# VectorE's second group of scans and maxima spread over step 0, and LoRA's second split put ahead of two fold sums

### What does this kernel compute?

```python
def reference(x, ptype, cat, expert, zX, zY, zR, ...):
    # 1: masked softmax pooling of each token over prefix, suffix or all others
    scores = tanh(x @ W1 + b1) @ v
    p = softmax(where(mask(ptype), scores[:, None, :], NEG_INF))
    x = x + (p @ x) / cnt[..., None]
    # 2: linear layer of the element's category
    x = x + x @ W[cat] + b[cat]
    # 3: feed-forward, 256 -> 1024 -> 256, with a common LoRA and one of the element's expert
    hid = relu(x @ wi.T + 2 * (lora_common_wi + lora_expert_wi))
    x = x + hid @ wo.T + 2 * (lora_common_wo + lora_expert_wo)
    # 4: Laplacian along channels and tokens, and a logistic reaction
    return x + zX * lap_x(x) + zY * lap_y(x) + zR * x * (1 - x)
```

### What does the change do?

In step 0 alone, ScalarE makes the third hidden chunk's high part ahead of the high parts of folds 6 and 7. VectorE runs the first scan and that chunk's low part ahead of the sums of folds 6 and 7, the second scan between `split_carry` and `split_p`, and the joining and block maxima ahead of `split_hidden(b, 5)`. In every step but the last, `split_lora(n, 1)` goes ahead of `add_w(n, 0)` and `add_w(n, 1)`. No instruction is added or taken out, and the lists of the other engines stay as they were.

```diff
 # ScalarE, step
+                if first:
+                    relu_hidden(b, 2)
                 split_w(b, 6)
                 split_w(b, 7)
...
-                relu_hidden(b, 2)
                 if not first:
+                    relu_hidden(b, 2)
                     linear(b - 1)
                 round_carry(n)
                 exps(n)
 # VectorE, step
                     split_lora(n, 0)
                     fill_rows(m3)
+                    scan_before(1)
+                    split_hidden(b, 2)
                 add_w(b, 6)
                 add_w(b, 7)
...
-                split_hidden(b, 2)
+                if not first:
+                    split_hidden(b, 2)
                 split_carry(n)
+                if first:
+                    scan_behind(1)
                 split_p(n)
                 split_hidden(b, 3)
+                split_lora(n, 1)
                 add_w(n, 0)
                 add_w(n, 1)
-                split_lora(n, 1)
                 split_hidden(b, 4)
                 finish_x1(n, 0)
                 add_w(n, 2)
                 add_w(n, 3)
                 if first:
-                    scan_before(1)
+                    join_maxima(1)
+                    block_maxima(1)
                 split_hidden(b, 5)
                 finish_x1(n, 1)
-                if first:
-                    scan_behind(1)
-                    join_maxima(1)
-                    block_maxima(1)
-                else:
+                if not first:
                     quadratic(b - 1)
                 split_hidden(b, 6)
                 split_x1(n)
```

### What does the profiler show before the change?

One profiled execution on the slowest core, in us unless ns is written; L12 is line 12 of the kernel. 1 busy time (PEld: TensorE's weight loads), 2 busy tenths in 40 slices (PEclk: granted clock), 3 DMA queues, 4 the chain that ended last, 5 costly groups with the idle time before them and its releaser, 6 DMA issues.

```text
span 294.2 us, 4999 instructions
## 1 busy us (share of the span) xinstructions
PE 279.8 (95%) x1365; PEld 214.9 (73%) x1365; DVE 219.7 (75%) x357; ACT 170.9 (58%) x300; POOL 190.3 (65%) x159
## 2 busy tenths in 40 slices
PE   8988998997998999999999999999999999999995
PEld 3436576775786887788788878787878877888772
DVE  1759846994669796888778795979597968874565
ACT  2266676552775657755693569457765676455212
POOL 1414295558369945995499738993699459935802
PEclk9999999997999999999999999999999999999999
DMA  7999420150121413061216031412223130012012
GB/s 251 239 414 375 118 46 3 24 136 0 45 64 48 115 74 96 12 163 68 75 38 160 0 137 41 108 52 107 72 70 91 74 107 0 0 75 71 0 71 74
DMA packets 15687, 27.32 MB, mean 93 GB/s; under 512 B 4676, under 2 KB 9284, under 8 KB 15414
## 3 DMA queue, kind: packets, MB, share of 16 engines
q1 hardware_dynamic: 14804, 26.82, 30.6%
q10 hardware_dynamic: 866, 0.29, 0.4%
HBM read 19.23 MB, written 4.19 MB: 80 GB/s over the span
## 4 chain that ended last, share of the span: by engine, by line
PE 71%; DVE 13%; issue 8%; ACT 6%; DVEq 0%; ACTq 0%
PE rb L334 8%; PE rb L336 7%; PE rb L335 7%; PE ob L334 7%; PE ob L335 7%; PE ob L336 7%; PE xb L334 4%; PE xb L335 3%; PE xb L336 3%; DVE la L1009 3%; DVE lb L1009 3%; DVE w_sum L1032 3%; PE tb L491 3%; PE tb L457 2%; PE ob L546 2%
## 5 line engine op out<-in xcount | busy, mean ns | idle before, releaser
L1038 DVE SCALAR_TENSOR_TENSOR hid_lo<-rb,hid_hi 128x512 fp32r<-128x512 f32 x64 | 43.9, 685 | 33.3 <-ACT hid_hi L733 33.2
L1210 POOL TENSOR_TENSOR wo_lo<-w_sum,wo_hi 128x512 fp32r<-128x512 f32 x32 | 41.8, 1326 | 35.6 <-ACT wo_hi L740 35.6
L733 ACT ACTIVATE hid_hi<-rb 128x512 fp32r<-128x512 f32 x64 | 38.0, 594 | 45.0 <-PE rb L336 45.0
L1210 POOL TENSOR_TENSOR wi_lo<-w_sum,wi_hi 128x512 fp32r<-128x512 f32 x32 | 41.2, 1308 | 33.3 <-ACT wi_hi L740 33.3
L334 PE MATMUL ob<-hid_hi,wo_hi 128*128 128x512 f32 x128 | 52.1, 407 | 1.2 <-DVE hid_lo L1038 1.0
L334 PE MATMUL rb<-x_hi,wi_hi 128*128 128x512 f32 x128 | 50.6, 395 | 0.0
L335 PE MATMUL ob<-hid_lo,wo_hi 128*128 128x512 f32 x128 | 50.1, 392 | 0.0
L336 PE MATMUL ob<-hid_hi,wo_lo 128*128 128x512 f32 x128 | 50.0, 391 | 0.0
L336 PE MATMUL rb<-x_hi,wi_lo 128*128 128x512 f32 x128 | 49.9, 390 | 0.0
L335 PE MATMUL rb<-x_lo,wi_hi 128*128 128x512 f32 x128 | 49.9, 390 | 0.0
L334 PEld LDWEIGHTS ob<-hid_hi,wo_hi 128*128 128x128 f32 x128 | 24.1, 188 | 7.3 <-issue 2.6
(11 more groups left out here) (169 smaller groups left out, 570.3 us busy)
## 6 DMA issues: line engine op xcount, KB each, us to landing
scratch<-xT_dram SPq DMA_DIRECT2D x8, 512.0 KB, 8.5
xn<-xn_dram SPq DMA_DIRECT2D x8, 512.0 KB, 5.6
out_dram<-scratch SPq DMA_DIRECT2D x7, 512.0 KB, 2.6
x_next<-x SPq DMA_DIRECT2D x14, 224.0 KB, 2.5
la_raw<-la_expert_dram SPq DMA_DIRECT2D x8, 320.0 KB, 4.2
lb_raw<-lb_expert_dram SPq DMA_DIRECT2D x8, 320.0 KB, 5.0
wc_raw<-wc_dram SPq DMA_DIRECT2D x8, 256.0 KB, 2.6
wi<-wi_dram SPq DMA_DIRECT2D x1, 1024.0 KB, 10.8
```

The costliest lines, as they stand in the source:

```text
L733: act.activation(hid_hi[:, k % 2, :], rb[k % 2][:, :], ACT.Relu).then_inc(s["hid_hi_done"], 1)
L1038: v.scalar_tensor_tensor(out=hid_lo[:, k % 2, :], in0=rb[k % 2][:, :], scalar=0.0, in1=hid_hi[:, k % 2, :].bitcast(F32), op0=ALU.max, op1= ...
L1210: pool.tensor_tensor(wfold(FOLDS[i], "lo"), w_sum[:, i % WS, :], wfold(FOLDS[i], "hi").bitcast(F32), ALU.subtract).then_inc(s["w_lo_done"], 1)
```

### How long did it take before?

| what | before |
|---|---|
| median of 3 runs | 296.86 us (296.43 to 297.18) |
| profiled execution, its own time | 296.04 us |
| its span, first to last instruction | 294.2 us |
| TensorE matmul busy | 279.8 us (95%) |
| VectorE busy | 219.7 us (75%) |
| ScalarE busy | 170.9 us (58%) |
| GpSimd busy | 190.3 us (65%) |
| mean granted TensorE clock | 0.993 |

### Faster or slower?

Change in run time: +2.2%.

| what | before | after |
|---|---|---|
| median | 296.64 us (295.51 to 297.18, 4 runs) | 302.98 us (302.52 to 304.10, 4 runs) |
| ratio to before | | 1.0224, 95% interval 1.0182 to 1.0266 |
| span of the profiled execution | 294.2 us | 301.0 us |
| mean granted TensorE clock in it | 0.993 | 0.994 |

The kernel is 2.2% slower; the forecast was 295.6 us.

The account below looks back on a forecast made before the run. TensorE was taken to bound the kernel, with the change acting where it waits for VectorE. Step 0 saves about 1.3 us (2.5 saved, 1.2 given back), other steps zero: 296.86 - 1.3 = 295.6 us, range 293.8 to 297.2.

Parts of the forecast that it names:

- the new order was counted at zero: Steps after step 0: TensorE's 3.4 us wait for LoRA's second split mostly moves to the sums; zero, 0.1 us either way each.
- the prediction's own counter-case: VectorE waits for ScalarE's LoRA parts, 0.3 us in each of six steps; step 0 gains nothing; 298.7 us; slower: chance 0.15.
- 1.3 us were to be saved: Step 0: 2.5 us saved by layer 2's earlier start at full clock, about 1.2 us given back at the maxima.
- the 2.29 us pause ahead of layer 2: Step 0: TensorE has no matmul for 2.29 us while VectorE reaches x1's low part after reverse scan and maxima.
- the 1.6 us of low clock: Step 0, behind the pause ahead of layer 2: granted clock 0.63 over 4.40 us, costing about 1.6 us.
- new pauses of 1.3 us ahead of the pooling: Step 0: new TensorE pause of about 1.3 us, as ScalarE's exponentials wait behind two more weight roundings and joining still precedes x1.
- 1.2 us ahead of the transposes: Step 0: second new TensorE pause, about 1.2 us, with the joining still ahead of the last two x1 blocks.
- 1.2 us for the maxima: Step 0: later transposes push back GpSimd's parts of the maxima, which have 2.75 us of slack; about 1.2 us given back.
- 1.74 us had been counted: Step 0: duration of VectorE's reverse scan, 1.74 us, to be taken out of the stretch before x1.
- Layer 2, forecast 0.9 us earlier: Step 0: despite new pauses, layer 2 starts only about 0.9 us earlier, at full clock; 2.5 us saved.

### Why was the prediction wrong?

**The main cause.** The change put LoRA's second split (`split_lora(n, 1)`, two VectorE instructions that make the low parts of LoRA's factors) ahead of two fold sums (`add_w`) in every step but the last, and from step 1 on it runs there into GpSimd's 1.89 us sum along the tokens. The 1024-column split takes 2.43 us instead of 1.57 (1.28 with GpSimd kept away), the two sums that used to run beneath GpSimd's operation now come behind it, and TensorE waits for them with its next two folds. Its time from the last matmul ahead of these folds to the first behind them went from 1.30 to 2.19 us in step 2, and a step in the middle from 31.08 to 32.03 us; of the 6.8 us that the span grew, 5.1 lie behind step 0. With that one change of order the kernel took 303.42 us; with the same order and GpSimd's operation held until the split was done it took 297.47 us, no different from before (ratio 1.0012, interval 0.9976 to 1.0048).

**The step that failed: the new order was counted at zero, because the next two folds need the split and both sums whatever the order.** That the next folds need all four instructions is right. The error was to take their durations as fixed. They depend on what GpSimd does meanwhile. In step 2, from the low part of the softmax weights to the fifth hidden chunk's, VectorE needed 4.50 us before (119.37 to 123.87), 5.68 us after (121.38 to 127.06) and 4.32 us with the new order and GpSimd held (123.33 to 127.65). Of the 1.18 us more, about 0.3 us are the wait for ScalarE's rounding with its latency, which the prediction's own counter-case had (0.3 us in each of six steps), and 0.86 us are the longer split. The hint was in the trace before: the split took 1.57 us in step 2, but 1.27 us in step 0, where GpSimd stood idle until its last 0.2 us (second row); the difference was already a wait for GpSimd.

```profile
46.84 1.29 DVE L1032 SCALAR_TENSOR_TENSOR w_sum<-tb,wo 128x512 f32<-128x512 f32 x2
...
53.71 1.27 DVE L1009 SCALAR_TENSOR_TENSOR la<-la_raw,cf,la 128x1024 fp32r<-128x1024 f32 x1
```

**Why the sums go beneath and the split does not.** The sums read one operand from PSUM, the split reads both tensors from SBUF. The Trainium skill, page "SBUF — State Buffer", section "Who interferes with whom", says that a VectorE instruction with two SBUF inputs contends with a GpSimd instruction that reads SBUF, and that one with at most one SBUF input, outside the two-port modes, doesn't. This case agrees: the pair of sums took 1.28 us beneath GpSimd's operation and 1.29 us where GpSimd stood idle (step 0 before, the first row above), the split 2.43 us beside it and 1.28 us without it.

**Step 0: 1.3 us were to be saved, 1.1 us were lost.** The prediction let the 2.29 us pause ahead of layer 2 go, with the 1.6 us of low clock behind it, and counted new pauses of 1.3 us ahead of the pooling, 1.2 us ahead of the transposes and 1.2 us for the maxima. It was right that the pause ahead of layer 2 goes, that two new ones come ahead of the pooling and the transposes, and that GpSimd's parts of the maxima come too late (1.2 us forecast, 1.00 us measured). Wrong were the sizes and the clock. The pause at the pooling is 2.05 us, not 1.3: the reverse scan, put ahead of the softmax weights' low part, took 2.30 us beside GpSimd's weight split, where 1.74 us had been counted. The two joins, 0.69 and 0.75 us before, took 1.61 and 1.67 us beside two more of GpSimd's splits, and the transposes waited 1.43 us. With the pauses that stood elsewhere, TensorE's pauses in step 0 came to 4.68 us instead of 3.81. Layer 2, forecast 0.9 us earlier, came later: 28.9 us behind step 0's mark (the first matmul of `carry_sums`) instead of 27.3; where the 0.9 us were to come from the prediction does not say, since its two new pauses are longer together than the 2.29 us that go. The 1.6 us of low clock weren't saved: they follow the new pause, 0.57 over 4.00 us, which is 4.00 x 0.43 = 1.7 us. With only step 0's part changed the kernel took 298.99 us (ratio 1.0112, interval 1.0063 to 1.0161). Its trace has 1.3 us more in step 0 than before, with no low clock there, so the work itself took about 2.9 us longer. The two parts don't add up: alone they cost 2.7% and 1.1%, together 2.2%. The low clock, which came in some of these traces in step 0 and in others not, may be why; that isn't shown.

**What was overlooked.** The high part of the third hidden chunk could not be made as soon as its matmuls were done: its buffer comes free with the first output chunk. ScalarE began it at 48.51 us, hardly ahead of the 48.70 before, released by that chunk's matmuls after 2.21 us of idle time. VectorE's two sums for the last folds, now behind that chunk, started at 49.75 us instead of 46.84, and ScalarE's work for the pooling came late as well, its carry rounding at 51.60 instead of 49.17 us (0.6 us of both is the later start of the whole step).

**Still open.** That the held order runs a middle step in 30.85 us instead of 31.08 is one trace each; the medians don't show a gain. What keeping GpSimd back is worth by itself is open too: with the old order and GpSimd held the kernel took 300.92 us, because layer 2 then waited for the low part of its weights from GpSimd (5.2 us in six waits).

### What carries over to other kernels?

When instructions change places on an engine, look up what the neighbour engine runs at the new place: VectorE operations with two SBUF inputs belong where GpSimd stands still, those with a PSUM operand can go beneath its work, as the rows of this kernel show. A duration that is longer than that of the same shape elsewhere in the trace (1.57 against 1.27 us) can be a wait in disguise, and it grows if the instruction is moved to the start of what it waits for. Filling pauses of one engine pays only if nothing that it delays is needed sooner than what it speeds up.

### What did the runs show of the hardware that was not expected?

VectorE's wait for GpSimd doesn't show as idle time: it is inside the instruction's duration (1.28, 1.57, 2.43 us for the same 128x1024 split, up to 2.79 us in step 1 with the new order alone). GpSimd pays in turn: its two 128x128 additions took 2.03 us together beside the second half of the split, and 0.88 us with GpSimd's sum held until the split was done, when they met only VectorE instructions with a PSUM operand. The Trainium skill, page "SBUF — State Buffer", section "SBUF: two separate sides", says that of a VectorE operation with two SBUF inputs and a GpSimd operation that reads SBUF, whichever starts first gets the shared pair of ports for the whole instruction, and the other blocks. The rows of step 2 after agree, with both engines as the loser: the split ended 1.08 us behind GpSimd's sum, within 0.2 us of its 1.28 us alone, and GpSimd's additions ended 0.91 us behind the split (126.25 and 125.34), where they take 0.88 us without it.

A pause's length did not decide by itself whether the granted clock fell behind it, to about 0.5 of the full clock in the slow matmuls (0.43 us from one to the next instead of 0.23), which is the lower of the two levels, 1.2 GHz. Behind 2.05 us in step 0 of the kernel after it fell; behind 2.04 us at the same place, with only step 0's part changed, it stayed at 1.00; and with LoRA's order alone it stayed at 1.00 behind 2.39 us ahead of layer 2, but fell to 0.72 over 6.00 us (94 to 100 us) behind 1.96 us in step 1. One such stretch is worth 1.6 to 1.7 us (4.40 x 0.37, 4.00 x 0.43 and 6.00 x 0.28), so differences of that size in one execution prove little.
